# Folding two layer norms into centred weights, loading x transposed, and pairing the value projection on the two halves of the array

### Which function is being tuned?

```python
def _layernorm(x, axis=-1, eps=1e-05):
    m = jnp.mean(x, axis=axis, keepdims=True)
    v = jnp.var(x, axis=axis, keepdims=True)
    return (x - m) / jnp.sqrt(v + eps)

# attention, N_HEAD = 16, hs = 16, kvl = 64
k_eff = (W_dq.T @ W_uq.T @ W_uk).reshape(nh, hs, kvl)
v_eff = (W_uv.T @ W_o.T).reshape(kvl, nh, hs).transpose(1, 0, 2)
c_kv = x @ W_dkv.T
q = (x @ W_dq.T @ W_uq.T).reshape(B, T, nh, hs).transpose(0, 2, 1, 3)
q_lat = jnp.einsum('bhtd,hdl->bhtl', q, k_eff)
attn = jnp.einsum('bhtl,bsl->bhts', q_lat, c_kv) / math.sqrt(hs)
attn = softmax(where(causal_mask, -inf, attn))
ctx = jnp.einsum('bhts,bsl->bhtl', attn, c_kv)
y = jnp.einsum('bhtl,hld->bhtd', ctx, v_eff).transpose(0, 2, 1, 3).reshape(B, T, C)

# the block
x = x + attention(_layernorm(x))
x = x + tanh(_layernorm(x) @ weight @ aux_weight1 @ aux_weight2 + bias)
```

### What was edited?

- The mean is taken out of the weights. For the first norm `w_down` is multiplied by a centring matrix in the prelude (`wdc`); for the second the rows of `w_1T` have their means subtracted (`w1c`) before the three weights are multiplied together. The two weight products run in the steps before the first batch, into `pv_ps`.
- The reciprocal standard deviations are applied behind the products: for the first norm on VectorE, when the projection down is evacuated (`latents`), from a tile `rbc` that holds one value for each token, spread over the partitions by way of a DRAM buffer `rs`; for the second on VectorE with the bias, one operation of 256 channels for each tile of tokens.
- x is loaded a second time with channels on partitions (`xT_in`, transposed by the host), so the transposes `A xT` fall away. Transposes for the second norm read the residual `x1` and no longer the normalised tensor.
- The values of a batch are one job, `A v`: two tiles of tokens with rows 64 to 127 into `sh_ps`, the other two with rows 0 to 63 into `pv_ps`. For this ScalarE copies the latent keys to partitions 0 to 63 (`keyT`).
- Transposes of the outputs read 113 rows instead of 128 (`Y_ROWS`).

```diff
+Y_ROWS = 32 * (HQ - 1) + HS + 1
 FILLS = (
     (0, 0, 0, "A down"), (0, 2, 0, "M 0"), (0, 3, 0, "Y 0"),
-    (1, 0, 0, "A v0"), (1, 2, 0, "M 1"), (1, 3, 0, "Y 1"), (1, 4, 1, "A v1"),
+    (1, 2, 0, "M 1"), (1, 3, 0, "Y 1"),
     (2, 0, 1, "D xT0"), (2, 1, 1, "D xT1"), (2, 2, 0, "M 2"), (2, 3, 0, "Y 2"),
-    (3, 0, 1, "A xT0"), (3, 1, 1, "A xT1"), (3, 2, 0, "M 3"), (3, 3, 0, "Y 3"),
+    (3, 0, 0, "A v"), (3, 2, 0, "M 3"), (3, 3, 0, "Y 3"),
 )
...
 # SyncE
+            def load_xT(b):
+                if b > 0:
+                    sp.wait_ge(filled, fill_no(b - 2 if b > 1 else -2, 0, "A down") + 1)
+                sp.dma_start(xT[:], xT_in[b].rearrange("(c p) t -> p c t", p=P)).then_inc(xT_in_ok, 16)
+
+            def write_rows(b):
+                sp.wait_ge(rs1_ok, b + 1)
+                sp.dma_start(rs[b].rearrange("(t p) -> p t", p=P), rstd[:],
+                             allow_slow_non_contiguous=True).then_inc(rs_out, 16)
+
+            def spread_rows(b):
+                sp.wait_ge(rs_out, 16 * b)
+                sp.wait_ge(emptied, fill_no(b - 2 if b > 1 else -2, 0, "A down") + 1)
+                sp.dma_start(rbc[:], rs[b].partition_broadcast(P)).then_inc(rbc_in, 16)
...
-                if s == 1 and has_batch(k + 3):
-                    load_x(k + 3)
+                if s == 1 and 2 <= k + 2 < NB:
+                    load_xT(k + 2)
+                    spread_rows(k + 2)
+                if s == 3 and has_batch(k + 3):
+                    write_rows(k + 3)
+                if s == 3 and has_batch(k + 4):
+                    load_x(k + 4)
...
 # GpSimd
-            def norm(b, src, into, mean_var, done, chain, ok, tmp):
...
-                for t in range(NT):
-                    last = nc.gpsimd.tensor_scalar(into[:, t, :], src[:, t, :], rstd_[:, t:t + 1],
-                                                   nshift_[:, t:t + 1], ALU.mult, ALU.add)
-                last.then_inc(ok, 1)
+            def reciprocal_root(b, variance, done, chain, ok, tmp, into):
+                pool.wait_ge(done, b + 1)
+                nc.gpsimd.tensor_scalar(tmp[:], variance, 1.0, EPS, ALU.mult, ALU.add).then_inc(chain, 1)
+                pool.wait_ge(chain, b + 1)
+                nc.gpsimd.tensor_tensor(into[:], tmp[:], half[:], ALU.pow).then_inc(ok, 1)
...
 # ScalarE
+            def keys_down(k):
+                act.wait_ge(emptied, fill_no(k, 0, "A down") + 1)
+                nc.scalar.activation(keyT[:], downT[L:P, :], ACT.Copy).then_inc(keyT_ok, 1)
+
+            def values(k, s, par):
+                def heads_of(whole):
+                    return whole.rearrange("p (t h d) -> p t h d", t=2, h=NH)
+                act.wait_ge(filled, fill_no(k, s, "A v") + 1)
+                nc.scalar.activation(vv[par][:, 2:4, :, 0:HS], heads_of(pv_ps[:]), ACT.Copy).then_inc(v_out, 1)
+                nc.scalar.activation(vv[par][:, 0:2, :, 0:HS], heads_of(sh_ps[:]), ACT.Copy).then_inc(emptied, 1)
...
+                    if a and s == 2 and u == 3:
+                        keys_down(k)
...
 # VectorE
+            def latents(k):
+                dve.wait_ge(filled, fill_no(k, 0, "A down") + 1)
+                dve.wait_ge(rbc_in, 16 * (k + 2 if k >= 0 else 1))
+                nc.vector.tensor_tensor(downT[:], sh_ps[:], rbc[:], ALU.mult).then_inc(emptied, 1)
+
+            def centre_w1():
+                dve.wait_ge(w1_in, 16)
+                for t in range(CT):
+                    last = nc.vector.bn_stats(wstats[:, t, :], w1T[:, t, :])
...
+                    last = nc.vector.tensor_scalar(w1c[:, t, :], w1T[:, t, :], wmv[:, t, 0:1], 1.0, ALU.subtract,
+                                                   ALU.mult)
...
             def add_bias(b, f):
+                dve.wait_ge(rs2_ok, b + 1)
                 dve.wait_ge(f_full, b * 2 + (f + 1))
-                nc.vector.tensor_tensor(hb[:, f], last_bank(b, f).rearrange("p (t c) -> p t c", t=2),
-                                        bias_b[:], ALU.add).then_inc(f_out, 1)
+                for t in range(2):
+                    last = nc.vector.scalar_tensor_tensor(hb[:, f, t], last_bank(b, f)[:, C * t:C * (t + 1)],
+                                                          rstd2[:, 2 * f + t:2 * f + t + 1], bias_b[:, t], ALU.mult,
+                                                          ALU.add)
+                last.then_inc(f_out, 1)
...
+                    if a and (s, i) == (0, 2):
+                        latents(k)
-                    if ahead and (s, i) == (0, 0):
-                        stats1(k + 2, [0, 1])
...
+                    if ahead and (s, i) == (2, 1):
+                        stats1(k + 3, [0, 1])
...
 # TensorE
             def fill(k, s, name, halves):
...
-                if name[:3] == "A x":
...
-                    for t in range(NT):
-                        last = nc.tensor.transpose(to[:, P * t:P * (t + 1)], xn[:, t, P * i:P * (i + 1)],
-                                                   ident[:])
-                elif name == "A down":
+                if name == "A down":
+                    if halves[0] == 0:
+                        pe.wait_ge(xT_in_ok, 16 * (k + 2 if k >= 0 else 1))
                     for c in halves:
-                        last = mm(to[:], wd[:, c, :], xnT[:, c, :], start=c == 0, stop=c == CT - 1)
-                elif name[:3] == "A v":
+                        last = mm(to[:], wdc[:, c, :], xT[:, c, :], start=c == 0, stop=c == CT - 1)
+                elif name == "A v":
+                    pe.wait_ge(keyT_ok, k + 2 if k >= 0 else 1)
+                    if k == -2:
+                        pe.wait_ge(centred, 2)
+                    else:
+                        pe.wait_ge(rest_ok, 4 * (k + 2))
+                        pe.wait_ge(yT_ok, 4 * k + 2)
+                        wait(pe, f_out, 2 * k - 1)
                     for t in range(2):
-                        at = P * (2 * i + t)
-                        last = mm(to[:, C * t:C * (t + 1)], downT[:, at:at + P], wv[:], start=True, stop=True)
+                        at, other = P * t, P * (2 + t)
+                        mm(sh_ps[:, C * t:C * (t + 1)], downT[L:P, at:at + P], wv[L:P, :], start=True, stop=True)
+                        last = mm(pv_ps[:, C * t:C * (t + 1)], keyT[:, other:other + P], wv[0:L, :], start=True,
+                                  stop=True)
...
                 elif name[:1] == "Y":
                     pe.wait_ge(yT_ok, k * 4 + s)
                     for t in range(NT):
-                        last = nc.tensor.transpose(to[:, P * t:P * (t + 1)], yT[:, (s + 1) % 2, P * t:P * (t + 1)],
-                                                   ident[:])
+                        last = nc.tensor.transpose(to[:, P * t:P * t + Y_ROWS],
+                                                   yT[0:Y_ROWS, (s + 1) % 2, P * t:P * (t + 1)],
+                                                   ident[0:Y_ROWS, 0:Y_ROWS])
                 else:
+                    b = NB - 1 if k == NB + 1 else k - 1
                     if i == 0:
-                        pe.wait_ge(xn2_ok, NB if known(k) and k == NB + 1 else k)
+                        pe.wait_ge(x1_ok, NQ * b + NQ)
                     for t in range(NT):
-                        last = nc.tensor.transpose(to[:, P * t:P * (t + 1)], xn2[:, t, P * i:P * (i + 1)],
+                        last = nc.tensor.transpose(to[:, P * t:P * (t + 1)], x1[b % 2][:, t, P * i:P * (i + 1)],
                                                    ident[:])
...
             def outputs(k, s, par):
...
                 pe.wait_ge(rest_ok, heads_before(k, s))
+                pe.wait_ge(v_out, min(k + (2 if s == 3 else 1), NB))
```

More of the change, by code:

```diff
@@ L41, with block_kernel @@
 HEADS = ((0, 3, 1, "p0"), (1, 3, 1, "p2"), (2, 2, 1, "f0"), (3, 2, 1, "f1"))
-FIRST = ("A xT0", "A xT1", "A down", "A v0", "A v1")
+FIRST = ("A down", "A v")
 LAST = ("D xT0", "D xT1")
-def block_kernel(nc, x, w_down, w_uq, w_uqT, w_uk, w_dq, w_uv, w_oT, w_1T, w_a1, w_a2, bias, out):
+def block_kernel(nc, x, xT_in, w_down, w_uq, w_uqT, w_uk, w_dq, w_uv, w_oT, w_1T, w_a1, w_a2, bias, rs, out):
     NB, T, C = x.shape
@@ L86, in second_bank @@
     def second_bank(k, name):
-        return known(k) and (k == -2 and FIRST.index(name) % 2 == 1 or k == NB + 1 and LAST.index(name) % 2 == 1)
+        return k == NB + 1 and LAST.index(name) % 2 == 1
     def wait(eng, sem, value):
@@ L120, in block_kernel @@
         wf = sb("wf", [P, CT, C])
+        wdc = sb("wdc", [P, CT, P])
+        w1c = sb("w1c", [P, CT, C])
+        wstats = sb("wstats", [P, CT, 6])
+        wmv = sb("wmv", [P, CT, 2])
+        cen = sb("cen", [P, 2, P])
         wq = sb("wq", [P, C])
@@ L175, in block_kernel @@
         sh_bf = sh_ps[:].bitcast(BF16)
-        w_in = sem("w_in")
+        wd_in = sem("wd_in")
+        wqk_in = sem("wqk_in")
+        wv_in = sem("wv_in")
+        w1_in = sem("w1_in")
         f_in = sem("f_in")
@@ L189, in block_kernel @@
         x_in = sem("x_in")
```

(140 more changed lines are left out.)

95 lines of the change are left out of this document (34 added, 61 removed).

### Where does the old version spend its time?

One profiled execution on the slowest core, in us unless ns is written; L12 is line 12 of the kernel. 1 busy time (PEld: TensorE's weight loads), 2 busy tenths in 40 slices (PEclk: granted clock), 3 DMA queues, 4 the chain that ended last, 5 costly groups with the idle time before them and its releaser, 6 DMA issues.

```text
span 1489.0 us, 36028 instructions
## 1 busy us (share of the span) xinstructions
PE 1442.2 (97%) x11802; PEld 870.9 (58%) x11802; DVE 1175.4 (79%) x5070; ACT 1034.1 (69%) x2081; POOL 689.4 (46%) x1483
## 2 busy tenths in 40 slices
PE   5999999999999999999999999999999999999995
PEld 2556666656666656665656665656665656665653
DVE  5888787887787887787887787887787887787771
ACT  2676677776677776677776677776677776677763
POOL 2344444554444554444554445554445554445332
PEclk9899999999999999999999999999999999999998
DMA  6243344343344343344343334343334343333220
GB/s 166 85 116 108 95 115 115 97 120 107 95 115 116 95 122 105 97 112 118 94 123 105 97 110 120 93 124 100 102 109 122 91 126 98 104 108 108 76 70 29
DMA packets 171326, 156.78 MB, mean 105 GB/s; under 512 B 21830, under 2 KB 171142, under 8 KB 171142
## 3 DMA queue, kind: packets, MB, share of 16 engines
q1 hardware_dynamic: 171142, 154.50, 36.9%
HBM read 35.32 MB, written 16.78 MB: 35 GB/s over the span
## 4 chain that ended last, share of the span: by engine, by line
PE 85%; ACT 8%; issue 4%; DVE 2%; POOL 1%; DMA 1%; SPq 0%; ACTq 0%; POOLq 0%; DVEq 0%
PE pv_ps L845 20%; PE s_ps L828 17%; PE st_ps L815 15%; PE pv_ps L794 7%; PE st_ps L810 7%; PE s_ps L747 4%; PE sh_ps L766 4%; PE sh_ps L777 4%; ACT probs L527 3%; ACT qpart L497 2%; PE sh_ps L783 2%; PE sh_ps L762 2%; PE sh_ps L770 2%; ACT vv L491 1%; DVE scrap L623 1%
## 5 line engine op out<-in xcount | busy, mean ns | idle before, releaser
L623 DVE CUSTOM_DVE_ANT_0 scrap<-s_ps,causal 128x512 bf16<-128x512 f32 (+3 forms) x2048 | 895.9, 485 | 241.0 <-PE s_ps L828 237.4
L527 ACT ACTIVATE probs<-st_ps 128x512 f32<-128x512 f32 x1280 | 701.2, 610 | 128.8 <-PE st_ps L815 126.7
L828 PE MATMUL s_ps<-ks,qs 96*128 96x512 bf16 (+3 forms) x2048 | 453.7, 302 | 3.2 <-DMA qs<-qpart 1.4
L815 PE MATMUL st_ps<-qs,ks 99*128 99x512 bf16 (+3 forms) x2048 | 446.7, 299 | 0.0
L810 PE MATMUL st_ps<-after,ident_b 128*128 128x256 bf16 (+1 forms) x1280 | 323.2, 253 | 9.2 <-ACT probs L527 8.3
L845 PE MATMUL pv_ps<-probs,vv 128*32 128x512 f32 (+3 forms) x4096 | 302.2, 436 | 0.8 <-ACT probs L527 0.8
L453 POOL TENSOR_TENSOR x<-x,yb 128x256 f32<-128x256 f32 x128 | 93.1, 727 | 382.0 <-DVE yb L636 382.0
L815 PEld LDWEIGHTS st_ps<-qs,ks 99*128 99x128 bf16 x2048 | 201.1, 98 | 94.0 <-issue 10.8
L828 PEld LDWEIGHTS s_ps<-ks,qs 96*128 96x128 bf16 x2048 | 180.8, 97 | 110.9 <-issue 43.8
L845 PEld LDWEIGHTS pv_ps<-probs,vv 128*32 128x32 f32 x4096 | 120.0, 109 | 202.7 <-issue 152.9
L532 ACT ACTIVATE yT<-pv_ps 128x512 f32<-128x512 f32 x128 | 76.5, 598 | 155.5 <-PE pv_ps L845 155.5
(11 more groups left out here) (101 smaller groups left out, 1599.1 us busy)
## 6 DMA issues: line engine op xcount, KB each, us to landing
ks<-kpart SPq DMA_DIRECT2D x384, 128.0 KB, 2.4
qs<-qpart SPq DMA_DIRECT2D x384, 128.0 KB, 2.4
xin<-x SPq DMA_DIRECT2D x32, 512.0 KB, 3.6
x<-x SPq DMA_DIRECT2D x32, 512.0 KB, 4.1
out<-xo SPq DMA_DIRECT2D x64, 256.0 KB, 2.3
qs<-nmT SPq DMA_DIRECT2D x128, 12.0 KB
wa<-w_a SPq DMA_DIRECT2D x2, 256.0 KB, 3.7
woT<-w_oT SPq DMA_DIRECT2D x1, 256.0 KB, 3.4
```

What stands on the lines that cost most here:

```text
L527: nc.scalar.activation(probs[p_slot(par, s, 0, u)][:, b, :], st_ps[:, v % DEEP, :], ACT.Exp, scale=SCALE).then_inc(exp_ok, 1)
L623: last = nc.vector.tensor_tensor_reduce(scrap[:, ring(n, i) % DEEP, at:at + w], s_ps[:, ring(n, i) % DEEP, at:at + w], causal[:, T - w:T], ...
L815: last = mm(to[:, at:at + T - P * j], ks[par][0:K_ST, h, P * j:P * (j + 1)], qs[par][0:K_ST, h, P * j:], start=False, stop=True, skip_grou ...
L828: last = mm(s_ps[:, ring(n, i) % DEEP, at:at + P * (j + 1)], qs[to][0:ROWS, h, P * j:P * (j + 1)], ks[to][0:ROWS, h, 0:P * (j + 1)], start ...
```

### How fast was the old version?

| | before |
|---|---|
| time, median of 3 | 1490.91 us (1490.58 to 1492.55) |
| the profiled execution | 1490.96 us, span 1489.0 us |
| TensorE matmul busy | 1442.2 us, 97% |
| TensorE weight load busy | 870.9 us, 58% |
| VectorE busy | 1175.4 us, 79% |
| ScalarE busy | 1034.1 us, 69% |
| GpSimd busy | 689.4 us, 46% |
| granted TensorE clock | 0.99 of full speed |
| chain that ended last | PE 85%, ACT 8%, issue 4%, DVE 2%, POOL 1%, DMA 1% |

### What happened to the run time?

Run time went up by 1.7%.

The change made the kernel slower: 1517.87 us, median of four runs (1513.24 to 1518.68), against 1491.62 us before, a ratio of 1.017 (95% interval 1.0147 to 1.0192). 1425 us was forecast. The profiled execution is the fastest of the four (1513.24 us, span 1511.4), so the figures read from it cover 22.4 us of a difference of 26.

The account below looks back on a forecast made before the run. The prediction took TensorE, busy for 97% of the span, to bound the kernel. Its sum was 1490.9 - 55 (columns) - 9 (shorter wait) - 5 (end) - 2 (start) + 5 (new waits) = 1425 us, range 1405 to 1450.

Parts of the forecast that it names:

- TensorE's columns: TensorE inside a batch: vanished x transposes, cheaper values products and narrower output transposes save 1.78 us, 55 us for 31 batches.
- paired products of the values: Projection to values on TensorE, both halves of the array: about 1.04 instead of 1.72 us a batch, 0.68 saved.
- narrower output transposes: Output transposes on TensorE, 113 of 128 columns: 0.05 us saved a group, four times a batch, 0.2 us.
- shorter wait between the values and the second norm's transposes: These transposes no longer directly follow the values' evacuation (0.63 us in the chain); half counted, 0.3 us, 9 us in all.
- new waits: Values and next outputs wait for the shared output accumulator: 0.15 us a batch allowed, 5 us added.
- ScalarE, 69% busy, with room: Whole kernel: VectorE (79%) and ScalarE (69%) have room, so time TensorE spends inside a batch and the two ends count.
- waits on the shared accumulator: Strongest way to a slower kernel: behind ScalarE's exponentials, 2.5 us a batch, 78 us, about 1498 us; chance of slower 0.05.
- The end: Last transposes start from the residual itself, without statistics, power and scaling before them in the chain: 5 us saved.
- The start: Two groups of transposes, their evacuations and the weight products go, VectorE gets a weight's centring: 2 us net saved.

### Why was the prediction wrong?

The main cause of the slowdown is one small DMA. The reciprocal deviations of a batch, 2 KB, are written to DRAM as 512 separate 4-byte elements, because they lie with tokens on partitions and are stored in token order. With this write replaced by one contiguous piece of the same size (ones in place of the scales), and no other transfer moved, the kernel took 1464.4 us instead of 1517.9, a ratio to before of 0.9817 instead of 1.017. With 128 pieces of 16 bytes, the whole computation kept, it took 1467.8 us. The forecast was 1425 us; of the 93 us between it and the measured time the write is 53.5; the other 39 are 28 in the middle and 15 at the start that the forecast had counted too well, less 4 at the end.

**What bounds.** The prediction priced TensorE's columns, because TensorE was busy for 97% of the span, and let the DMA side go unpriced: its sum has no term for the new write, nor for the x load and the write moved into step 3, ahead of the stores, the residual and then the rows of maxima. That is the step that failed. In the trace after the change the DMA engines are 59.1% busy in the 11 us behind the write and carry 0.69 MB; with the write in one piece 1.59 MB at 47.5%. The rows of maxima, 12 KB that TensorE needs at once, land 4.4 us after their issue in the batch looked at, and TensorE waits 48.8 us for them over the batches, against 0.3 before and 5.1 with the write in one piece. The waits come with a second cost, of the clock: in the steady batches TensorE was granted half clock for 20.5 us in all, and for none with the write in one piece; if its work takes twice as long at half clock, that is up to 10 of the 41.6 us that the write cost in the middle of the run (an estimate from these two figures). The Trainium skill's page "DMA: Bandwidth & Descriptors", section "Rules for kernel authors", says that a non-contiguous last dimension lowers to one descriptor for each element; the trace agrees: with 128 pieces in place of 512 there are 11,904 packets fewer, exactly 384 for each of 31 writes. The same page, in "Specifications", states that transfers under 512 bytes make the DMA engine read, modify and write; no run here shows that step, and pieces of 16 bytes, far under 512, cost almost nothing here (1467.8 against 1464.4 us).

**The bytes were innocent.** 16 MB less of x transposed left the waits at 47.4 us and the time at 1522.4 us. Moving the x load from behind the write back to step 1 gave 1501.2 us, so the pile of transfers behind the write makes it worse, and with a third of the pile gone the kernel is still 37 us slower than with the write in one piece. Then it is ScalarE that starts late on the outputs, idle 31 us longer ahead of them than with the write in one piece; what holds it is open.

**TensorE's columns: right.** The forecast had the paired products of the values at 1.04 us instead of 1.72 and the narrower output transposes at 0.05 us less a group. Measured: 0.41 + 3 x 0.21 = 1.04 us, and 0.39 us instead of 0.45.

**What they are worth: mis-sized.** 55 us were expected of these columns in the middle of the run and 9 more of a shorter wait between the values and the second norm's transposes, less 5 for new waits, 59 in all. With the scattered write out of the way the middle shrank from 1409.8 to 1378.9 us, by 31. TensorE's waits for exponentials rose from 6.9 to 20.4 us, and those for the rows of maxima from 0.3 to 5.1. The forecast had ScalarE, 69% busy, with room; around the turn from step 0 to step 1 it has the high and middle parts of queries and keys besides the exponentials, and ends last there. From the rows of step 0 to those of step 1 a steady batch took 0.3 us less (11.5 to 11.2), although a job of 0.86 us had gone. With 0.87 us of columns put back at that place the run took 0.25 us a batch more: some 0.6 us of the removed job had been free, since without it TensorE waits there, in part for exponentials and in part for the rows of maxima. Over 31 batches that is 19 of the missing 28 us. From the rows of step 1 to those of step 2 a steady batch took 0.82 us less (10.71 to 9.89), where 0.91 of columns and 0.3 of the shorter wait ahead of the second norm's transposes were counted; of that wait's 9 us nothing shows, though no run isolates it. The waits on the shared accumulator, by which the forecast had allowed 0.05 for a slower kernel (1498 us), appear in no list of waits: the kernel was slower by a path that the forecast did not name.

**The ends.** The end came out 6.4 us shorter where 5 were forecast; the 2.17 us of scaling are gone from the chain there. With the write in one piece it was 9.2 us shorter, so the nearness of 6.4 to 5 owes something to luck. The clock has a part: from 1470 to 1480 us the kernel before ran at a mean granted clock of 0.50, the one after at 0.80 from 1500 to 1511 us and the one with the write in one piece at 0.93 in its last 9 us. The start came out the other way: 2 us less were forecast, and it grew by 18.1. Of these, 4.6 us left with the scattered write. The other 13.5 stand in the trace mostly as one wait: VectorE now takes the statistics of batch 2 between its first maxima, two steps earlier than before, and stands for that batch's load, 16.1 us with the change and still 11.0 with the write in one piece. Issuing that load and the bias earlier brought the first maxima 6.1 us forward, from 55.6 us, in the kernel with pieces of 16 bytes (1467.8 to 1463.0 us in all); how much of the rest is the two weight products that now run among the first scores was not tried. The clock adds to it: from 10 to 20 us the mean granted clock is still 1.00 of full speed, from 20 to 30 us 0.65, after TensorE had stood for 5.5 us, and 0.50 (1.2 GHz) from 30 to 50 us, where it did almost nothing. The kernel before had a stretch of low clock there too, 0.57 and 0.58 from 30 to 50 us; by these means half clock was granted for about 17 us of the first 70 before the change and 34 after it. The first of the two weight products, which ran ahead of it before, now falls into it, and takes 601 ns an instruction against 379. The window from 30 to 40 us of the kernel after (us, busy time of PE, PEld, DVE, ACT, POOL, then the clock, DMA share and GB/s):

```profile
30.00:40.00 10.00, 0.07 (x1) 0.00 (x0) 0.00 (x0) 0.00 (x0) 0.00 (x0) 0.50 1.03 215
```

### What carries over to other kernels?

Price every new DMA by the number of its pieces and by what is issued behind it on the same queue, not by its bytes alone: ask which small, urgent transfer comes next. A layout in which each partition writes its own few values in a row, with the reader permuting, takes nearly all of the harm away (here for 0.42 us more of VectorE a batch). And work removed from a bounding engine pays only where that engine is what ends last; look at each place in the chain, since an average of 69% says nothing about the stretch in which the second engine is just as long. Putting an idle piece of the removed work back at one place, as was done here, prices that place.

### What was not expected of the hardware?

- At the start, the reader of a 2 KB write of 512 elements of 4 bytes was free 8.6 us after the write's issue (35.02 to 43.57 us), with one piece 3.9 us (35.32 to 39.24) and with 128 pieces of 16 bytes 4.5 us (36.00 to 40.46). The 4-byte packets themselves are short in the record, 9 ns in the median, and in the batch shown above all but a few start within 1.5 us of one another; it is the 1,024-byte packets behind them that are long. From 729 to 740 us these take 143 ns in the mean and up to 2.7 us; over the whole run it is 71 ns, against 58 with the write in one piece.
- The waits for the maxima went with a lower clock: between about 80 and 1430 us TensorE was granted half clock for 20.5 us in all with the scattered write. It was 37.5 us where x transposed was not reloaded, 6.8 with the x load back in step 1, and none before the change or with the write in one piece or in runs of 16 bytes. The first time, TensorE had stood for 2.3 us, until 161.6 us, and the granted clock was 0.99 from 162 to 163 us and 0.50 from 163 to 166 us.
